# Who makes the gates and row numbers of each expert: ten GpSimd operations between experts, or three VectorE operations inside the second chunk

## What was changed

VectorE gets a function `tags`, called inside the second chunk (`c == 1`) of each expert, behind that chunk's other work. Three VectorE operations over all 11 columns replace ten GpSimd operations over 10 columns and 1 (five each): a comparison fused with the multiplication, a copy of the gates, and an addition fused with the addition of -1. As they read all partitions of column 10, of which only 4 are loaded, GpSimd clears that column of both `xs` buffers once at its start. `tags_s` counts 2 per expert instead of 4. GpSimd's wait for all adds of the expert before, ahead of its first add of an expert, stays.

```diff
--- before.py
+++ after.py
...
-            router indexed past_dve past_pool past_sp scattered0 scattered1
+            router indexed xs_cleared past_dve past_pool past_sp scattered0 scattered1
...
@@ -411,7 +411,7 @@
 
 
                 if not isinstance(e, int) or e >= 2:
-                    sp.wait_ge(S["tags_s"], (e - 1) * 4)
+                    sp.wait_ge(S["tags_s"], (e - 1) * 2)
                     apart(sp, "past_sp")
                 chunk_done(sp, "xt2_mm", 1, e - 1, 0)
                 apart(sp, "past_sp")
@@ -434,6 +434,7 @@
                 sp.dma_start(w2raw[par][:], w2[e, :, :].rearrange("(c f) h -> f c h", f=P)).then_inc(S["w_in"], 16)
 
             load_weights(0, 0)
+            sp.wait_ge(S["xs_cleared"], 2)
             for n in range(2):
                 sp.wait_ge(S[f"scattered{n}"], BATCHES // 2 * 2 * TILES * 16)
             load_expert(0, 0)
@@ -1129,10 +1130,24 @@
                 v.tensor_tensor(w2p[par][:, 1, :, :], w2raw[par][:], w2p[par][:, 0, :, :].bitcast(F32), ALU.subtract
                                 ).then_inc(S["w_lo"], 1)
 
+            def tags(e, par):
+
+                dve.wait_ge(S["xs_in"], e * 32 + 32)
+                if not isinstance(e, int) or e > 0:
+                    added_all(dve, e - 1)
+                apart(dve, "past_dve")
+                v.scalar_tensor_tensor(vacant[:], xs[par][:, :, DIM + 1], 0.0, spare[:], ALU.is_equal, ALU.mult
+                                       ).then_inc(S["vacant_s"], 1)
+                v.tensor_copy(row_gate[par][:], xs[par][:, :, DIM]).then_inc(S["tags_s"], 1)
+                dve.wait_ge(S["vacant_s"], e + 1)
+                apart(dve, "past_dve")
+                v.scalar_tensor_tensor(row_token[par][:], xs[par][:, :, DIM + 1], -1.0, vacant[:], ALU.add, ALU.add
+                                       ).then_inc(S["tags_s"], 1)
+
             def weigh_results(e, par, c, s):
                 chunk_done(dve, "yt_mm", 1, e, c)
                 if isinstance(e, int) or c == 0:
-                    dve.wait_ge(S["tags_s"], 4 * e + 4)
+                    dve.wait_ge(S["tags_s"], 2 * e + 2)
 
                 back, since = (c - 2) % NCH, e if c >= 2 else e - 1
                 if not isinstance(e, int) or since >= 0:
@@ -1173,6 +1188,9 @@
                         weigh_results(e - 1, 1 - par, c + 1, s)
                     if c == 0:
                         rest_of_weights(e + 1, 1 - par)
+                    if c == 1:
+                        tags(e, par)
+            dve.wait_ge(S["spare_made"], 2)
             experts(dve, body2)
             e = EXPERTS - 1
             s = (NCH * EXPERTS - 1) % 2
@@ -1209,6 +1227,8 @@
             def start():
                 for n in range(2):
                     g.memset(v_sb[n][:], 0.0).then_inc(S["v_ones"], 1)
+                for n in range(2):
+                    g.memset(xs[n][:, 10, :], 0.0).then_inc(S["xs_cleared"], 1)
                 pool.wait_ge(S["v_ones"], 2)
                 for n in range(2):
                     g.memset(v_sb[n][:, :, :, HD:2 * HD], 1.0).then_inc(S["v_ones"], 1)
@@ -1271,30 +1291,11 @@
 
             def body2(e, par):
 
-                pool.wait_ge(S["xs_in"], e * 32 + 32)
-                if not isinstance(e, int) or e > 0:
-                    added_all(pool, e - 1)
-                apart(pool, "past_pool")
-                for n, a, b in ((P, 0, 10), (USED - 10 * P, 10, 11)):
-                    g.tensor_copy(row_gate[par][0:n, a:b], xs[par][0:n, a:b, DIM]).then_inc(S["tags_s"], 1)
-                    pool.wait_ge(S["spare_made"], 2)
-                    g.tensor_scalar(vacant[0:n, a:b], xs[par][0:n, a:b, DIM + 1], 0.0, None, ALU.is_equal
-                                    ).then_inc(S["vacant_s"], 1)
-                    pool.wait_ge(S["vacant_s"], e * 6 + 3 * (a // 10) + 1)
-                    apart(pool, "past_pool")
-                    g.tensor_tensor(vacant[0:n, a:b], vacant[0:n, a:b], spare[0:n, a:b], ALU.mult).then_inc(S["vacant_s"], 1)
-                    pool.wait_ge(S["vacant_s"], e * 6 + 3 * (a // 10) + 2)
-                    apart(pool, "past_pool")
-                    g.tensor_tensor(vacant[0:n, a:b], vacant[0:n, a:b], xs[par][0:n, a:b, DIM + 1], ALU.add
-                                    ).then_inc(S["vacant_s"], 1)
-                    pool.wait_ge(S["vacant_s"], e * 6 + 3 * (a // 10) + 3)
-                    apart(pool, "past_pool")
-                    g.tensor_scalar(row_token[par][0:n, a:b], vacant[0:n, a:b], -1.0, None, ALU.add).then_inc(S["tags_s"], 1)
                 for c in range(NCH):
                     s = (par * NCH + c) % 2
                     chunk_done(pool, "ys_s", 1, e, c)
                     if c == 0:
-                        pool.wait_ge(S["tags_s"], 4 * e + 4)
+                        pool.wait_ge(S["tags_s"], 2 * e + 2)
                     if c == 0 and (not isinstance(e, int) or e > 0):
                         added_all(pool, e)
                     apart(pool, "past_pool")
```

## The computation

```python
x = x + xattn(layernorm(x), ctx)                # first stage
xf = layernorm(x).reshape(4096, 128)            # what the experts see
probs, k_idx = top_k(softmax(xf @ router_w.T), 2)   # then scaled to sum to 1
# each expert takes at most 1281 rows, in order of arrival
h = silu(einsum('ech,ehf->ecf', buf, w1))       # 128 -> 512
out_buf = einsum('ecf,efh->ech', h, w2)         # 512 -> 128
out = x + layernorm(x) + sum over the 2 choices of out_buf[expert, slot] * prob
```

## Where the time went without the edit

| what | value |
|---|---|
| time, median of 3 runs (lowest to highest) | 603.98 us (603.66 to 605.69) |
| the profiled execution's own time | 607.17 us |
| its span in the profile | 605.0 us |
| busy in the span: PE / DVE / ACT / POOL | 423.4 / 343.2 / 263.5 / 376.0 us |
| chain of waits over the span: POOL / issue / SPq / DMA / PE | 35% / 26% / 14% / 11% / 9% |
| scatters into `out`, L1302, 88 of them | 140.9 us, mean 1601 ns |
| mean granted TensorE clock | 0.855 of full speed |

### One profiled run, no edit

How to read it: one execution, slowest core, us unless ns; L and a number is a source line. 1 busy time by engine, 2 the same in 40 slices (tenths; PEclk the granted TensorE clock), 3 DMA queues, 4 the chain that set the end, 5 groups by cost and what they waited for, 6 DMA issues and landing times.

```text
span 605.0 us, 16774 instructions
## 1 busy us (share of the span) xinstructions
PE 423.4 (70%) x5554; PEld 330.8 (55%) x5554; DVE 343.2 (57%) x1071; ACT 263.5 (44%) x578; POOL 376.0 (62%) x392
## 2 busy tenths in 40 slices
PE   3365678888988888879878610896959678695610
PEld 2244456666766666657656400785748466584500
DVE  4772447686888888877857531572734526353210
ACT  1112235544545554445545301886546564573400
POOL 5531114566777777775756764057878687687874
PEclk9995789898999999898989755898778796896955
DMA  9887675668877878777763335242544435342322
GB/s 187 216 216 177 173 175 160 171 127 164 173 162 165 187 163 165 145 151 152 175 127 42 44 58 117 76 98 26 107 94 41 96 31 104 62 35 20 33 22 21
DMA packets 89616, 70.51 MB, mean 117 GB/s; under 512 B 9632, under 2 KB 76448, under 8 KB 89056
## 3 DMA queue, kind: packets, MB, share of 16 engines
q1 hardware_dynamic: 68576, 60.36, 38.8%
q0 software_dynamic: 20992, 9.53, 18.5%
HBM read 39.11 MB, written 31.00 MB: 116 GB/s over the span
## 4 chain that ended last, share of the span: by engine, by line
POOL 35%; issue 26%; SPq 14%; DMA 11%; PE 9%; ACT 1%; DVE 1%; POOLq 1%; DVEq 0%; ACTq 0%
POOL out L1302 17%; POOL queues L1205 10%; PE bank L455 7%; DMA maxima_scratch<-maxT 6%; SPq L354 3%; SPq L334 3%; SPq L352 2%; SPq L339 2%; POOL rest L1256 2%; POOL qk L1253 1%; DMA k_pack<-k_scratch 1%; POOL base L1228 1%; DVE ys L1144 1%; DMA k_scratch<-parts 1%; ACT parts L799 1%
## 5 line engine op out<-in xcount | busy, mean ns | idle before, releaser
L1302 POOL DMA_INDIRECT out<-ys,row_token x88 | 140.9, 1601 | 55.7 <-issue 34.9
L874 DVE TENSOR_REDUCE maxima<-bank 128x4 f32<-128x512 f32 x128 | 87.5, 686 | 67.1 <-PE bank L455 65.8
L1205 POOL DMA_INDIRECT queues<-rows,index x64 | 100.9, 1577 | 19.8 <-issue 19.8
L743 ACT ACTIVATE probs<-bank 128x512 f32<-128x512 f32 x128 | 76.4, 597 | 81.7 <-PE bank L455 81.1
L455 PE MATMUL bank<-xTp,w1p 128*128 128x512 f32 (+1 forms) x288 | 76.5, 424 | 6.9 <-DVE xTp L1120 6.9
L455 PE MATMUL bank<-q_pack,k_pack 128*128 128x64 bf16 x1024 | 55.0, 199 | 34.9 <-DMA q_pack<-maxima_scratch 32.5
L845 ACT ACTIVATE hid<-bank 128x512 f32<-128x512 f32 (+1 forms) x96 | 52.2, 543 | 47.0 <-PE bank L455 40.4
L1167 DVE TENSOR_TENSOR hidp<-hid,hidp 128x512 fp32r<-128x512 f32 (+1 forms) x96 | 56.8, 602 | 23.5 <-ACT hidp L849 20.6
L455 PEld LDWEIGHTS bank<-xTp,w1p 128*128 128x128 f32 x288 | 57.4, 226 | 20.5 <-issue 5.5
L455 PE MATMUL bank<-k_pack,q_pack 128*64 128x128 bf16 x1024 | 56.6, 238 | 16.1 <-DMA k_pack<-k_scratch 14.8
L455 PEld LDWEIGHTS bank<-q_pack,k_pack 128*128 128x128 bf16 x1024 | 39.2, 101 | 49.0 <-DMA q_pack<-maxima_scratch 31.9
(11 more groups left out here) (107 smaller groups left out, 713.1 us busy)
## 6 DMA issues: line engine op xcount, KB each, us to landing
k_pack<-k_scratch SPq DMA_DIRECT2D x64, 192.0 KB, 3.9
q_pack<-q_scratch SPq DMA_DIRECT2D x64, 128.0 KB, 3.2
queues<-empty SPq DMA_DIRECT2D x8, 682.5 KB, 7.3
xs<-queues SPq DMA_DIRECT2D x8, 650.0 KB
q_scratch<-parts SPq DMA_DIRECT2D x16, 192.0 KB
k_scratch<-parts SPq DMA_DIRECT2D x16, 192.0 KB
xin<-in_x SPq DMA_DIRECT2D x16, 128.0 KB, 3.5
cin<-in_ctx SPq DMA_DIRECT2D x16, 128.0 KB, 3.4
```

Source lines behind the costliest of these rows:

```text
L743: nc.scalar.activation(probs[u % 2][:], bb[u % 2][:], ACT.Exp).then_inc(S["prob_s"], 1)
L874: v.reduce_max(maxima[par][:, 4 * hg:4 * hg + 4, i2], ab[u % 2][:].rearrange("p (h c) -> p h c", c=P), AX).then_inc(S["max_s"], 1)
L1205: g.indirect_dma_start(queues, bass.IndirectOffsetOnAxis(ap=index[par][:, n:n + 1], axis=0), rows[par][:, n // TILES, n % TILES, :], None, ...
L1302: g.indirect_dma_start(out, bass.IndirectOffsetOnAxis(ap=row_token[par][0:n, t:t + 1], axis=0), ys[s][0:n, col // P, :], None, compute_op= ...
```

## On the chip

New time over old: 0.9717, so faster.

| | before | changed |
|---|---|---|
| time, median of 4 runs (lowest to highest) | 604.65 us (603.66 to 605.69) | 587.03 us (584.22 to 592.17) |
| ratio, 95% interval | | 0.9717 (0.9661 to 0.9773) |
| profiled execution: own time, span | 607.17, 605.0 us | 592.17, 590.4 us |
| POOL / DVE busy | 376.0 / 343.2 us | 358.3 / 341.4 us |
| start of the first to start of the last add into `out` | 198.99 us | 179.69 us |

17.6 us less by the medians. The profiled execution of the changed kernel was the longest of its four, and its first stage ended 3.65 us later than in the trace before (last scatter into the queues at 371.77 instead of 368.12); the second stage has to be compared by itself, and there the breaks lost 17.5 us. All other adds together went from 154.33 to 152.54 us, and the first add came 0.9 us later behind the last scatter into the queues (30.63 us, 29.73 before).

The account below looks back on a forecast made before the run. GpSimd's indirect adds were taken to pace the kernel from 404 us; taking tags and ys out of seven breaks between experts saves 2.0 us each, 14 us in all, giving 590 us, between 584 and 597.

Parts of the forecast that it names:

- GpSimd's time is the pace: Second stage, from 404 us: GpSimd's indirect adds follow every 1.85 us, 0.30 idle included, with breaks only between experts.
- The series in the break: Between experts: 6.34 us from last add to next first add; tags until 499.75, ys 0.69, GpSimd 1.1 behind its start.
- VectorE's share for nothing: Second chunk: three VectorE operations of some 0.3 us each fall into idle time, except perhaps in the first expert.
- The first expert: Start of the second stage: the three VectorE operations might not fall into idle time there; no cost in the expected time.
- `ys` early enough: Before the break: ys needs only the second chunk's adds, last issued by 491.24, while the expert's last add ends at 496.63.
- The landing as the new bound: Between experts: the wait until the last adds land stays, at about 498.55; the next add starts near 499.5, not 501.59.
- Matrix work as no next limit: Second stage: matrix work is not the next limit, as VectorE finishes its share of an expert with 10 us to spare.
- The term that was mis-sized: Rest of each break: landing at about 498.55 plus 0.8 to 1.1 us release and issue, saving 2.0 us per boundary.
- The way to the other side: Break stays 6.3 us through late small-add landing and 1.5 us release, first expert delayed: 604.5 us; chance of same 0.05.

## Afterwards

### Why the prediction was right

The main cause of the measured 17.6 us: GpSimd paces the second stage with its indirect adds, and at each of seven boundaries between experts the tags, the `ys` that waited for them, and that wait's release stood in series behind the last add. The change took all of it out of the boundary and left only the landing of the last adds (the time until their data is written and their semaphore releases the next) and the issue of the next: the seven breaks, each from the start of an expert's last add to the start of the next expert's first, fell from 44.66 to 27.15 us, 17.5 less.

- GpSimd's time is the pace (forecast: adds every 1.85 us, breaks only between experts). Right, though the mean between adds was 1.93 us: with the ten operations moved out of the break but left on GpSimd the breaks fell by 20 us, yet some 3.5 us came back between the second and the third chunk of each expert, and the kernel took 615.17 us beside 605.89. Here moving work paid only where it left the engine that paces.
- The series in the break (forecast: tags, then 0.69 of `ys`, then 1.1 to the first add). Right: with five operations over the full width in place of ten, still on GpSimd and in the break, the breaks lost 9.74 us where the trace before had promised 7 times 1.45, and the kernel took 598.11 us beside 605.89. Taking off `ys` alone is not enough: with only the gates made by VectorE `ys` was done 2.9 us before the next add, which still waited for the row numbers, and the kernel took 602.71 us beside 605.89.
- VectorE's share for nothing (forecast: three operations of some 0.3 us in idle time). Right, and smaller: 0.15, 0.15 and 0.17 us each, in a stretch in which VectorE goes on to idle for 4.40 us. The first expert, a delay that the forecast allowed for but didn't price, seems to have paid: with the tags on VectorE its first add came 30.3 to 30.6 us behind the last scatter into the queues, with all of them on GpSimd 29.4 to 29.7.
- `ys` early enough (forecast: it needs only the second chunk's adds). Right: it was written at 488.98, 2.15 us before the expert's last add was issued.
- The landing as the new bound (forecast: what stays of the break is the wait until the last adds have landed). Right: with the odd experts adding to a tensor of their own, so that nobody waits for the expert just before (and the output lacks their share), the breaks shrank to 1.67 us each and the kernel to 571.62 us.
- Matrix work as no next limit (forecast: VectorE is done with an expert 10 us early). Right: even in that last kernel the adds followed each other 0.30 us apart at the boundaries.

The term that was mis-sized is what stays of the break: the forecast put the landing 3.3 us behind the start of the last add and the next add at 4.25, which gave 2.0 less per boundary and 14 us in all. It borrowed the landing from a full scatter of 128 rows of 130 floats into the queues. Measured were landings of 2.47 to 3.73 us with a mean of 3.07, and breaks of 3.88 in the mean, so 2.50 less per boundary. Release and issue were 0.81 in the mean, at the low end of the 0.8 to 1.1 forecast.

That the 3.3 us came so near was luck, as two errors behind it cancelled. The forecast read that scatter as landing 3.6 us behind the end of its issue, from 367.81 to 371.45. But 367.81 is the end of one scatter and 371.45 the landing of the next, the last one, as GpSimd's timeline of the kernel before shows:

```profile
366.15 1.66 POOL L1205 DMA_INDIRECT queues<-rows,index  x1 [0.31 <-issue]
368.12 1.54 POOL L1205 DMA_INDIRECT queues<-rows,index  x1 [0.30 <-issue]
```

So it landed 3.33 us behind the start of its own issue and 1.8 behind the end. The forecast then added its 3.6 to the end of the expert's last add of 128 rows and let the add of four rows behind it have landed by then. In the changed kernel it is the other way round. The profile's view of the last add of 128 rows alone, at 489.28, and then of the add of four rows alone, at 491.13, gives from issue to landing:

```profile
DMA to landing us min/median/max: 3.3/3.3/3.3
```

```profile
DMA to landing us min/median/max: 3.7/3.7/3.7
```

At all seven boundaries the 128 rows landed 3.3 us behind their own start, some 1.5 behind the start of the last add, and the four rows landed 1.0 to 2.3 us after them: the small add sets the end of the break. With the scatter read rightly and counted from the start of the small add, the same rows give 3.33 us.

The way to the other side was a break that stays at 6.3 us because the last small add lands late and its release takes 1.5 us. The small add did land late at three boundaries, about 3.7 us behind its start, but release and issue took no more than 0.9; the longest break was 4.55 us.

### What to carry to other kernels

Where one engine's issues pace a stage, read the break between two of its runs as a series of terms in the chain of waits, and ask what will be the next wait once each is gone: here only 2.5 us could be had of 6.4, because a landing that nobody had visibly waited for lay hidden beside the tags. Read a landing from the start of the very transfer that lands, and ask of each transfer still under way which lands last. Small operations on the pacing engine were paid here by their number, not their width (4x1 to 128x11), and moving them to another place on the same engine gained nothing. Handing only a part to another engine can also miss, if the rest still ends last.

### What the runs showed of the hardware

- A small GpSimd operation cost almost the same at both widths here: 179 ns for 4x1 and 205 for 128x10, in the same operation of the kernel before; between two that depend on each other another 0.18 to 0.20 us of waiting passed (0.51 once). That is why halving their number helped as computed.
- GpSimd's small operations were longer beside a working VectorE. With only the gates moved, the 4x1 multiplication took 0.64 us beside VectorE's splitting of the weights, which reads two tensors in SBUF, and 0.179 in the mean with VectorE idle; the comparison at 469.33 took 0.22 beside `ys`, whose results come from a PSUM bank and only its gates from SBUF, as much as with VectorE idle (0.218 in the mean). No DMA moved data there between 469 and 472.5 us. The Trainium skill (SBUF — State Buffer, Who interferes with whom) says that a VectorE instruction with two SBUF inputs contends with a GpSimd instruction that reads SBUF, and one with at most one SBUF input does not. The trace agrees: 0.64 us in place of 0.179 beside the first kind, 0.22 in place of 0.218 beside the second. The two are different operations, and no run varied what VectorE does beside one of them alone.
- The landing of the same four-row add came in two sizes in the changed kernel, 2.47 to 2.70 and 3.68 to 3.73 us from its start. At two boundaries of the longer kind, at 467.53 and 491.13, the load of the next weights was moving data before the landing; at 445.38 it came later, and behind 514.54 there was none. But at the third of the longer kind, at 422.00, the load began to move data only at 425.6, as the add landed, so it can't be the whole reason. The cause stays open. Seven boundaries of either kind differ by about 8 us, as much as the runs of the changed kernel (584.22 to 592.17); whether that spreads the runs is not shown.
